# Causal attention block on eight cores: row maxima written into fp16 transpose columns, GpSimd order and query copies changed

## The chip, the cores and the metric

The kernel runs on all 8 cores of one Trainium2 chip. Each core computes a quarter of the query rows of one of the two batches and reads all weights. The metric is device time in microseconds (us) of the slowest core.

## The reference

Only the attention half is touched by the change. Two batches of 512 rows, 512 columns, 32 heads of 16:

```python
h = _layernorm(x) * (1 + ca) + sa                 # sa, ca, ga, ... from silu(c) @ wmod
qkv = h @ qkv_w + qkv_b
q, k, v = jnp.split(qkv, 3, axis=-1)              # 32 heads of 16
q = _rope(q, cos, sin); k = _rope(k, cos, sin)
scores = jnp.einsum('bqhd,bkhd->bhqk', q, k) * scale
scores = scores + (1.0 - causal) * MASK_VAL
probs = jax.nn.softmax(scores, axis=-1)           # max is taken over the keys of each query
ctx = jnp.einsum('bhqk,bkhd->bqhd', probs, v).reshape(b, s, e)
x = x + ga * (ctx @ out_w + out_b)
# then a second layer norm and a feed-forward block, with gate gb
```

## The kernel before

Queries, keys and values are projected with fp32 operands split into a high and a low part (three passes); ScalarE makes the high parts, GpSimd and VectorE the low parts. Rotated queries and keys are stacked in fp16 as four slots of 16 for each head: high, a second copy or low part, and one slot that holds a constant on the key side and the row maximum on the query side. The 32 heads go in eight quads. For a quad, TensorE first computes scores by query (four matmuls), VectorE adds the mask and takes the maximum of each row; the four maxima of the quad are negated and stored as a column of a zeroed fp16 block, TensorE transposes that block, and ScalarE (VectorE for the last quad) copies the row into the query tile. Only then can TensorE compute the scores by key with the maximum subtracted in the same matmul, ScalarE take exponentials, and TensorE sum the contexts. So each quad passes from TensorE to VectorE, back to TensorE, to ScalarE and to TensorE again, and up to two quads overlap. GpSimd runs the rotary additions and the low blocks of the V weights in turn before this, and gates, weights and casts beside it.

Of the kernel before, what the change touches and what calls it, by code (L numbers as in the profile page):

```python
# [11 lines left out]
ALU = mybir.AluOpType  # L12
# [4 lines left out]
P = 128  # L17
B, S, E = 2, 512, 512
H, D = 32, 16
# [6 lines left out]
KB = E // P  # L26
# [40 lines left out]
def adaln_block(nc, x_keys, x_own, qkv_w, qkv_b, out_w, out_b, c1, c2t, w1t, w2t, c_cols, wmod,  # L67
                selectors, rotary, masks, halves, out):
    ctx = ExitStack()
    with ctx:  # L70
        def sb(name, shape, dt=F32, on=ctx):
            return on.enter_context(nc.sbuf_tensor(name, shape, dt))

        def sem(name):
            return ctx.enter_context(nc.semaphore(name))
# [23 lines left out]
        eps_sb = sb("eps_sb", [P, 1])  # L99
        first_root = sb("first_root", [P, 1])  # L100
        moments = sb("moments", [P, TB, 6])
        row_max = sb("row_max", [P, H])
        max_cols = sb("max_cols", [P, 8, P], F16)
        rden = sb("rden", [P, QUADS, 4])
        c1_raw = sb("c1_raw", [P, KB, RANK])
# [22 lines left out]
        kc = sb("kc", [P, TB, H, SLOTS, D], F16, keys)  # L128
# [101 lines left out]
        s_max_clear = sem("max_columns_cleared")  # L230
# [17 lines left out]
        s_pads = sem("paddings_set")  # L248
# [44 lines left out]
        s_q1 = [sem(f"q_copied{i}") for i in range(2)]  # L293
        s_a = sem("scores_by_query")
        s_rm = sem("row_maxima")
        s_m = sem("maxima_stored")
        s_t2 = sem("q_with_max_transposed")
        s_q2 = sem("q_with_max_copied")
        s_b = sem("scores_by_key")
# [27 lines left out]
        MAX_ROW = 2 * D  # L327
# [101 lines left out]
        def _(pool):  # L429
            chain = [0]  # L430

            def link(ins):

                chain[0] += 1
                ins.then_inc(s_pool, 1)
                pool.wait_ge(s_pool, chain[0])
# [1 line left out]
            pool.memset(silu_pad[:, :, :], 0.0).then_inc(s_pads, 1)  # L438

            link(pool.memset(kc[:, :, :, 2, :], 0.0))  # L440
            pool.memset(kc[:, :, :, 2, 0:1], 1.0).then_inc(s_pads, 1)
            pool.memset(qc[:, :, 2, :], 0.0).then_inc(s_pads, 1)
            link(pool.memset(v_sb[:, :, :, D:2 * D], 0.0))
            pool.memset(v_sb[:, :, :, D:D + 1], 1.0).then_inc(s_pads, 1)
# [17 lines left out]
            def weights_low(n, k):  # L462
                pool.wait_ge(s_wqh, n * KB + k + 1)
                pool.tensor_tensor(wq_lo[:, n, k, :], wq_raw[:, n, k, :], wq_hi[:, n, k, :].bitcast(F32), ALU.subtract  # L464
                                   ).then_inc(s_wql_pool, 1)

            def rope_add(u):

                pool.wait_ge(s_rs, u + 1)
                pool.tensor_tensor(rot[:, u % 2, :, :], rot[:, u % 2, :, :], rot2[:, u % 2, :, :], ALU.add).then_inc(s_rope, 1)  # L470

            def add_weighed(i, k):

                slot = MOD_SLOTS[WEIGHED[i]]
                pool.wait_ge(s_weighed, KB * i + k + 1)
                if k > 1:
                    pool.wait_ge(s_added, (KB - 1) * i + k - 1)
                dst = weighed_sum(WEIGHED[i]) if k == KB - 1 else wm[:, slot, 0, :]
                pool.tensor_tensor(dst, wm[:, slot, 0, :], wm[:, slot, k, :], ALU.add).then_inc(s_added, 1)  # L479
# [1 line left out]
            for part, k in POOL_LOW[0:6]:  # L481
                weights_low(part, k)
            for u in range(KQ_UNITS):
                rope_add(u)
                if u < KB:
                    weights_low(*POOL_LOW[6 + u])
            for k in range(1, KB):
                add_weighed(0, k)

# [15 lines left out]
            g = gate_bc[:, 0, :]  # L505
# [244 lines left out]
        def _(dve):  # L750
# [142 lines left out]
            def copy_values(j):  # L893

                u = unit_of["v", j]
                dve.wait_ge(s_qkv, u + 1)
                dve.wait_ge(s_pads, 4)
                dve.tensor_copy(v_sb[:, j, :, 0:D], ps[:, UNIT_BANKS[u], :].rearrange("p (h d) -> p h d", h=H)
                                ).then_inc(s_vev, 1)
# [3 lines left out]
            def row_maximum(w):  # L903
                dve.wait_ge(s_a, w + 1)
                if w % 4 == 2:
                    dve.wait_ge(s_a, w + 2)
                if w == 0:
                    dve.wait_ge(s_masks, 16 * MASKS)
                mask = mask_late if w % 4 < 2 else mask_early
                keys = S if w % 4 < 2 else S // 2  # L910
                dve.tensor_tensor_reduce(masked[:, w % 4, 0:keys], ps[:, BANKS_A[w], COLS_A[w]], mask[:, :], 1.0, LOWEST,  # L911
                                         ALU.add, ALU.max, row_max[:, w:w + 1]).then_inc(s_rm, 1)

            def store_maxima(g):
                dve.wait_ge(s_rm, 4 * (g + 1))
                if g == 0:
                    dve.wait_ge(s_max_clear, 1)
                if g >= 2:
                    dve.wait_ge(s_t2, g - 1)
                dve.tensor_scalar(max_cols[:, 4 * (g % 2):4 * (g % 2) + 4, MAX_ROW], row_max[:, 4 * g:4 * g + 4], -1.0, None,  # L920
                                  ALU.mult).then_inc(s_m, 1)

            def copy_max_row(g):
                dve.wait_ge(s_t2, g + 1)
# [14 lines left out]
            for g in range(QUADS):  # L939
                for w in range(4 * g, 4 * g + 4):  # L940
                    row_maximum(w)
                    if w == 10:
                        copy_values(3)
                store_maxima(g)
                if g == 0:
                    copy_queries(1)
                if g == QUADS - 1:

                    copy_max_row(g)
# [130 lines left out]
            g = gate_bc[:, 1, :]  # L1080
# [15 lines left out]
        def _(pe):  # L1096
# [40 lines left out]
            def qkv(u, ks=range(KB)):  # L1137
                kind, j = UNIT_TILES[u]
                part = PARTS[kind]
                cols = slice(0, S, SHARE) if kind == "q" else slice(j * P, (j + 1) * P)  # L1140
                if ks[0] == 0:

                    if kind == "v" and j == 0:

                        pe.wait_ge(s_rs, 3)
                    if kind == "v" and j == 2:

                        pe.wait_ge(s_rs, 4)
                    if kind == "v" and j == 3:

                        pe.wait_ge(s_kc[0], TB)
                for k in ks:
                    if j == 0:
                        wait_weights(part, k)
                    if u == 0 or (u, k) == (2, 0):
                        pe.wait_ge(s_hlo, 1 if (u, k) == (0, 0) else k + 2)
                    three_passes(pe, ps[:, UNIT_BANKS[u], :], [(h_hi[:, i, cols], h_lo[:, i, cols]) for i in range(KB)],
                                 [(wq_hi[:, part, i, :], wq_lo[:, part, i, :]) for i in range(KB)], [k])
                if ks[-1] == KB - 1:
                    if u == 0:  # L1160
                        pe.wait_ge(s_bias, 1)
                        pe.wait_ge(s_rows, 1)
                    pe.matmul(ps[:, UNIT_BANKS[u], :], part_rows[:, (1, 0, 2)[part], :], bias_parts[:, :], start=False, stop=True,
                              skip_group_check=True).then_inc(s_qkv, 1)
# [61 lines left out]
            V = [unit_of["v", j] for j in range(TB)]  # L1226
# [32 lines left out]
            def scores_by_query(w):  # L1259
                if w % (H // 2) == 0:  # L1260

                    half = w // (H // 2)
                    pe.wait_ge(s_q1[half], 2)
                    pe.wait_ge(s_kc[half], TB)

                if w == 0:
                    pe.wait_ge(s_vcp, 1)
                elif w == 1:
                    pe.wait_ge(s_rs, KQ_UNITS)
                elif w < 4:  # L1270

                    pe.wait_ge(s_vcp, 2)
                else:
                    if w == 6:
                        pe.wait_ge(s_vcp, 3)
                    pe.wait_ge(s_rm, w - 3 if w % 4 < 2 else 4 * (w // 4))

                pair = 2 * (w // 4) + w % 2
                late = w % 4 < 2
                queries = slice(TB // 2, TB) if late else slice(0, TB // 2)  # L1280
                pe.matmul(ps[:, BANKS_A[w], COLS_A[w]], qt2[:, pair, queries, :, :].rearrange("p u h q -> p (u h q)"),  # L1281
                          kt[:, pair, 0:S if late else S // 2], start=True, stop=True).then_inc(s_a, 1)

            def transpose_with_max(g):
                pe.wait_ge(s_m, g + 1)
                if g >= 1:
                    pe.wait_ge(s_q2, g)
                for i in range(4):
                    a, late = i % 2, i < 2
                    at = (g % 2) * 4 * ROWS + a * 2 * ROWS + late * ROWS  # L1290
                    mm = pe.transpose(ps16[BANK_T2][:, at:at + ROWS], max_cols[:, 4 * (g % 2) + i, :], ident16)
                mm.then_inc(s_t2, 1)
# [84 lines left out]

            scores_by_query(0)  # L1380
            scores_by_query(1)
            qkv(V[2], range(2, 3))
            scores_by_query(2)
            qkv(V[2], range(3, KB))
            scores_by_query(3)
            transpose_keys(3, range(1, 2))
            scores_by_query(4)
# [227 lines left out]
```

## Time and profile before

| what | value |
| --- | --- |
| median of 3 runs | 131.42 us (131.1 to 131.83) |
| profiled execution: its time | 131.09 us |
| profiled execution: span of the slowest core (6) | 129.3 us |
| spans of all cores | 126.2 to 129.3 us |
| mean granted TensorE clock, by core | 0.959 (core 6) to 0.987 |
| busy share of the span | TensorE 85%, VectorE 69%, ScalarE 56%, GpSimd 54% |
| chain that ended last | TensorE 56%, VectorE 25%, ScalarE 8%, issue 5%, GpSimd 3% |
| store of the maxima in that chain | 3% of the span |

The span runs from a core's first to its last instruction; the time of the execution is a little longer. The chain is followed back from the last instruction to what released each step, so its shares tell which engine the end waited for; "issue" in it is time in which an engine waited for nothing that the profile shows. PE is TensorE, DVE VectorE, ACT ScalarE and POOL GpSimd. In rows of the timeline, the bracket gives the idle time of the engine ahead of the instruction and what released it.

### The profile page before, as it was taken

What the parts mean: (1) busy time and instruction counts of PE and PEld (TensorE: products, weight loads), DVE (VectorE), ACT (ScalarE), POOL (GpSimd) and SP (SyncE); (2) the same over time, 40 slices, a digit from 0 to 9 for tenths busy, and PEclk for the clock granted to TensorE, in tenths of its full rate; (3) what the DMA queues carried; (4) which work ended last, traced back from release to release, by engine and by line L of the source; (5) the groups of instructions that cost most, each with busy time, mean ns of one, the idle gap of its engine ahead of it and who ended that gap; (6) DMA issues with size and microseconds to landing.
All of it is one profiled execution on the core that took longest, in us unless ns stands there. A gap on an engine that the chain in (4) does not pass through costs nothing.

```text
span 129.3 us, 2453 instructions; the slowest of 8 cores (126.2 to 129.3 us)
## 1 busy us (share of the span) xinstructions
PE 109.6 (85%) x921; PEld 84.3 (65%) x921; DVE 89.0 (69%) x202; ACT 72.4 (56%) x116; POOL 70.2 (54%) x61
## 2 busy tenths in 40 slices
PE   0199789999999697979995389997978999999990
PEld 0198655878977584645673157886644888988880
DVE  1898244999559228799892987578789499991022
ACT  3971685781867997794994428799575000302000
POOL 8993307594998995173999996035994000000000
PEclk9999999999999999999999955999996799999999
DMA  3999999999960000002999999999950000000011
GB/s 103 165 311 316 279 343 337 253 288 247 355 104 10 0 0 3 0 0 65 286 290 270 313 339 328 304 319 258 268 227 4 0 0 5 0 0 0 0 41 41
DMA packets 13255, 20.92 MB, mean 162 GB/s; under 512 B 1542, under 2 KB 4870, under 8 KB 13244
## 3 DMA queue, kind: packets, MB, share of 16 engines
q1 hardware_dynamic: 13088, 20.62, 54.7%
q10 hardware_dynamic: 156, 0.14, 0.4%
q8 instruction: 7, 0.11, 0.4%
q14 instruction: 4, 0.03, 0.1%
HBM read 20.50 MB, written 0.26 MB: 161 GB/s over the span
## 4 chain that ended last, share of the span: by engine, by line
PE 56%; DVE 25%; ACT 8%; issue 5%; POOL 3%; ACTq 1%; DVEq 0%
PE ps L1519 9%; PE ps L350 5%; PE ps L1281 5%; PE ps L352 4%; PE ps L351 4%; PE ps L1341 4%; PE ps L1311 4%; PE ps L1374 3%; DVE max_cols L920 3%; DVE wq_lo L850 2%; POOL rot L470 2%; PE ps L1102 2%; PE ps L1121 2%; ACT wm L573 2%; DVE stats L793 2%
## 5 line engine op out<-in xcount | busy, mean ns | idle before, releaser
L464 POOL TENSOR_TENSOR wq_lo<-wq_raw,wq_hi 128x512 fp32r<-128x512 f32 x10 | 14.7, 1483 | 9.5 <-ACT wq_hi L578 9.5
L350 PE MATMUL ps<-wq_hi,h_lo 128*128 128x512 f32 x36 | 15.8, 440 | 1.2 <-POOL wq_lo L464 1.2
L352 PE MATMUL ps<-wq_hi,h_hi 128*128 128x512 f32 x36 | 14.2, 395 | 0.0
L351 PE MATMUL ps<-wq_lo,h_hi 128*128 128x512 f32 x36 | 14.1, 392 | 0.0
L673 ACT ACTIVATE probs<-ps 128x512 f32<-128x512 f32 (+1 forms) x16 | 11.1, 704 | 4.7 <-PE ps L1317 4.6
L1202 PE MATMUL ps<-silu_pad 128*128 128x128 f32 x46 | 7.5, 330 | 6.1 <-DVE silu_pad L769 6.1
L1519 PE MATMUL ps<-w,hid_t 128*128 128x256 f32 x56 | 12.4, 379 | 0.0
L1281 PE MATMUL ps<-kt,qt 128*128 128x512 f16 (+1 forms) x32 | 11.0, 358 | 1.6 <-DVE row_max L911 0.9
L1519 PEld LDWEIGHTS ps<-w,hid_t 128*128 128x128 f32 x56 | 10.5, 190 | 1.3
L1202 PEld LDWEIGHTS ps<-silu_pad 128*128 128x128 f32 x46 | 7.0, 240 | 6.5 <-DVE silu_pad L769 6.1
L530 POOL TENSOR_TENSOR w_lo<-w,w_hi_later 128x512 fp32r<-128x512 f32 (+1 forms) x9 | 9.5, 1089 | 2.5 <-ACT w_hi_later L687 2.5
L911 DVE CUSTOM_DVE_ANT_0 masked<-ps,mask_late 128x512 bf16<-128x512 f32 x16 | 10.4, 683 | 0.5 <-PE ps L1281 0.5
L719 ACT ACTIVATE hid_t<-ps 128x512 f32<-128x512 f32 (+1 forms) x4 | 2.1, 543 | 14.9 <-PE ps L1505 14.9
L911 DVE CUSTOM_DVE_ANT_0 masked<-ps,mask_early 128x256 bf16<-128x256 f32 x16 | 6.2, 422 | 5.0 <-PE ps L1281 4.9
L479 POOL TENSOR_TENSOR wm<-wm 128x512 f32<-128x512 f32 x5 | 6.7, 1344 | 5.2 <-ACT wm L573 4.9
L350 PEld LDWEIGHTS ps<-wq_hi,h_lo 128*128 128x128 f32 x36 | 7.3, 203 | 3.4 <-POOL wq_lo L464 1.6
L1341 PE MATMUL ps<-probs,v_sb 128*32 128x128 f32 (+3 forms) x256 | 8.1, 250 | 1.4 <-issue 1.4
L470 POOL TENSOR_TENSOR rot<-rot 128x512 f32<-128x512 f32 x5 | 7.8, 1564 | 2.2 <-DVE rot L863 2.2
L352 PEld LDWEIGHTS ps<-wq_hi,h_hi 128*128 128x128 f32 x36 | 7.2, 201 | 1.4
L1341 PEld LDWEIGHTS ps<-probs,v_sb 128*32 128x32 f32 x256 | 5.4, 115 | 4.1 <-issue 2.9
L920 DVE TENSOR_SCALAR max_cols<-row_max 128x4 f16<-128x4 f32 x8 | 7.8, 978 | 0.3
L1311 PE MATMUL ps<-qt,kt 128*128 128x256 f16 (+3 forms) x64 | 7.9, 254 | 0.0
(165 smaller groups left out, 282.2 us busy)
## 6 DMA issues: line engine op xcount, KB each, us to landing
wm<-in_wmod SPq DMA_DIRECT2D x4, 1024.0 KB, 13.7
w<-in_w1t SPq DMA_DIRECT2D x3, 1024.0 KB, 13.2
w<-in_w2t SPq DMA_DIRECT2D x3, 1024.0 KB, 17.2
wm<-in_wmod SPq DMA_DIRECT2D x4, 512.0 KB, 9.6
wq_raw<-in_qkv_w SPq DMA_DIRECT2D x2, 1024.0 KB, 12.6
xk<-in_x_keys SPq DMA_DIRECT2D x4, 256.0 KB, 5.0
wq_raw<-in_qkv_w SPq DMA_DIRECT2D x4, 256.0 KB, 9.7
ow<-in_out_w SPq DMA_DIRECT2D x1, 1024.0 KB, 10.4
```

What stands on the lines that cost most here:

```text
L350: eng.matmul(out_ap, l_lo, r_hi, start=k == 0, stop=False, skip_group_check=True)
L351: eng.matmul(out_ap, l_hi, r_lo, start=False, stop=False, skip_group_check=True)
L352: mm = eng.matmul(out_ap, l_hi, r_hi, start=False, stop=k == len(lhs) - 1, skip_group_check=True)
L464: pool.tensor_tensor(wq_lo[:, n, k, :], wq_raw[:, n, k, :], wq_hi[:, n, k, :].bitcast(F32), ALU.subtract).then_inc(s_wql_pool, 1)
L673: act.activation(probs[:, g % 2, cols], src, ACT.Exp).then_inc(s_e, 1)
L911: dve.tensor_tensor_reduce(masked[:, w % 4, 0:keys], ps[:, BANKS_A[w], COLS_A[w]], mask[:, :], 1.0, LOWEST, ALU.add, ALU.max, row_max[:, w ...
L920: dve.tensor_scalar(max_cols[:, 4 * (g % 2):4 * (g % 2) + 4, MAX_ROW], row_max[:, 4 * g:4 * g + 4], -1.0, None, ALU.mult).then_inc(s_m, 1)
L1202: pe.matmul(ps[:, bank, 0:KB * STRIP], silu_cols, silu_cols, start=True, stop=True)
L1281: pe.matmul(ps[:, BANKS_A[w], COLS_A[w]], qt2[:, pair, queries, :, :].rearrange("p u h q -> p (u h q)"), kt[:, pair, 0:S if late else S // ...
L1311: pe.matmul(ps_all[:, at:at + 2 * n], kt[:, 2 * g + a, j * P:(j + 1) * P], qt2[:, 2 * g + a, j:TB, :, :].rearrange("p u h q -> p h u q"), ...
L1341: mm = pe.matmul(ps[32 * quad:32 * quad + 32, BANKS_CTX[part], c0 + OWN * j:c0 + ROWS], v_sb[:, j, 4 * g + quad, :], probs[:, g % 2, at:at ...
L1519: mm = pe.matmul(ps[:, BANKS_Y[half], 0:E // 2], hid_t[:, m, :], w2[:, m, c0:c1], start=m == 0, stop=m == MB - 1, skip_group_check=True)
```

## The change

The masked reduction of VectorE writes its maximum straight into the fp16 column that is transposed; the separate store with its negation is gone, and the constant on the key side turns from 1 to -1 instead. The semaphore of the store goes too: transposes wait for the reductions, and reductions of later quads wait for the transpose that last read their column. GpSimd makes each low block of V ahead of a rotary addition instead of behind it. The second copy of queries on VectorE stands behind the maxima of the second quad (index 1) instead of the first. On TensorE the third step of V tile 2 stands ahead of the first scores by query, the fourth ahead of the third scores; and the transpose of the maxima waits for the copy two quads back instead of one.

```diff
-        row_max = sb("row_max", [P, H])
...
-            pool.memset(kc[:, :, :, 2, 0:1], 1.0).then_inc(s_pads, 1)
+            pool.memset(kc[:, :, :, 2, 0:1], -1.0).then_inc(s_pads, 1)
...
             for u in range(KQ_UNITS):
-                rope_add(u)
                 if u < KB:
                     weights_low(*POOL_LOW[6 + u])
+                rope_add(u)
...
+                if w == 0:
+                    dve.wait_ge(s_max_clear, 1)
+                if w % 4 == 0 and w >= 8:
+                    dve.wait_ge(s_t2, w // 4 - 1)
                 mask = mask_late if w % 4 < 2 else mask_early
                 keys = S if w % 4 < 2 else S // 2
                 dve.tensor_tensor_reduce(masked[:, w % 4, 0:keys], ps[:, BANKS_A[w], COLS_A[w]], mask[:, :], 1.0, LOWEST,
-                                         ALU.add, ALU.max, row_max[:, w:w + 1]).then_inc(s_rm, 1)
-
-            def store_maxima(g):
-                dve.wait_ge(s_rm, 4 * (g + 1))
-                if g == 0:
-                    dve.wait_ge(s_max_clear, 1)
-                if g >= 2:
-                    dve.wait_ge(s_t2, g - 1)
-                dve.tensor_scalar(max_cols[:, 4 * (g % 2):4 * (g % 2) + 4, MAX_ROW], row_max[:, 4 * g:4 * g + 4], -1.0, None,
-                                  ALU.mult).then_inc(s_m, 1)
+                                         ALU.add, ALU.max, max_cols[:, w % 8, MAX_ROW:MAX_ROW + 1]).then_inc(s_rm, 1)
...
-                store_maxima(g)
-                if g == 0:
+                if g == 1:
                     copy_queries(1)
...
             def transpose_with_max(g):
-                pe.wait_ge(s_m, g + 1)
-                if g >= 1:
-                    pe.wait_ge(s_q2, g)
+                pe.wait_ge(s_rm, 4 * (g + 1))
+                if g >= 2:
+                    pe.wait_ge(s_q2, g - 1)
...
+            qkv(V[2], range(2, 3))
             scores_by_query(0)
             scores_by_query(1)
-            qkv(V[2], range(2, 3))
+            qkv(V[2], range(3, KB))
             scores_by_query(2)
-            qkv(V[2], range(3, KB))
             scores_by_query(3)
```

## Rows read from the trace of the kernel before

**Rows 1.** Timeline, 41 to 56 us: start, duration, engine, line, [idle before <-releaser].

```profile
41.87 1.27 POOL L464 TENSOR_TENSOR wq_lo<-wq_raw,wq_hi 128x512 fp32r<-128x512 f32 x1
...
43.19 0.50 PE L350 MATMUL ps<-wq_hi,h_lo 128*128 128x512 f32 x1 [1.17 <-POOL wq_lo L464]
...
53.69 1.41 DVE L889 COPY qt<-ps 64x1024 f16<-64x1024 f16 x2
...
55.89 0.39 PE L1281 MATMUL ps<-kt,qt 128*128 128x512 f16 x1 [0.88 <-DVE row_max L911]
```

**Rows 2.** Timeline, 70 to 76 us, VectorE, GpSimd and TensorE.

```profile
70.81 3.97 POOL L518 TENSOR_TENSOR c_parts<-c_raw,c_parts 32x1792 fp32r<-32x1792 f32 x1
...
71.20 3.62 DVE L920 TENSOR_SCALAR max_cols<-row_max 128x4 f16<-128x4 f32 x1
...
74.87 0.61 PE L1291 MATMUL ps<-halves_sb,max_cols 128*128 128x128 f16 x4 [2.73 <-DVE max_cols L920]
```

**Rows 3.** Windows by stage: stretch, us, busy per engine, granted clock (PEclk), DMA share.

```profile
76.00:85.00 9.00, 9.00 (x149) 7.14 (x145) 5.62 (x19) 6.29 (x12) 3.81 (x4) 0.71 1.00 314
```

More of the change, by code:

```diff
@@ L295, in adaln_block @@
         s_rm = sem("row_maxima")
-        s_m = sem("maxima_stored")
         s_t2 = sem("q_with_max_transposed")
```

## The prediction

> Where the change acts the kernel is bound by the hand-over of each quad between TensorE and VectorE, and just before it by GpSimd. Three terms lie on the path that sets the end.
>
> First, the last low block of V is made at 41.87 us, behind a rotary addition, and TensorE stands 1.17 us for it [rows 1]. One place earlier it finishes before it is needed, and the last rotary addition follows sooner as well. I count 1.0 us. The first V block should fit into GpSimd's idle time before the first rotary addition, so keys are not delayed.
>
> Second, the query copy of 1.41 us stands between the maxima of the first two quads, and TensorE waits 0.88 us for a maximum behind it [rows 1]. Moved back a quad it is still needed soon, so I count only 0.3 us.
>
> Third, and largest: the store of four maxima takes 3.62 us, ending just as GpSimd's 3.97 us subtraction ends, and TensorE waits 2.73 us for it [rows 2]. This looks like VectorE being held off while GpSimd works on SBUF; the reduction's own write of the maximum has no such second step. That wait goes. Behind it the granted clock is 0.71 while TensorE is busy for all 9.00 us [rows 3]; without the idle stretch most of the fall should go, for about 1.5 us. Sum on this core: 1.0 + 0.3 + 2.7 + 1.5 = 5.5 us. The other cores' spans are up to 3 us shorter and probably gain less, so the slowest core after will be another, and I take 4.6 us off the median.
>
> The strongest way to a slower result: the moved query copies are held off by GpSimd's additions as the store was, by 3 us, and the V block delays the first rotary addition and all keys by a further 1.3 us, while ScalarE limits the later quads anyway, for 132.5 us.
>
> Predicted: 126.8 us, range 124.6 to 129.6; chance of faster 0.89, same 0.06, slower 0.05.

## The result and the profile after

The changed kernel took 127.13 us (median of 4 runs, 126.84 to 127.95) against 131.58 us for the kernel before on the same chip (131.1 to 131.83): ratio 0.966, 95% interval 0.962 to 0.970. Ratios and intervals, here and below, go by fast runs alone and medians by all runs, so a ratio can differ from the quotient of two medians. The profiled execution took 127.06 us; its slowest core, again core 6, spans 125.3 us, the others 120.6 to 124.1 us.

The page of the kernel after: the span, the busy times, the granted clock by slice, and the chain by engine.

```profile
span 125.3 us, 2443 instructions; the slowest of 8 cores (120.6 to 125.3 us)
...
PE 108.4 (87%) x921; PEld 84.3 (67%) x921; DVE 81.0 (65%) x194; ACT 72.0 (57%) x116; POOL 71.4 (57%) x61
...
PEclk9999999999999999999999599996899999999999
...
PE 55%; DVE 17%; ACT 11%; issue 8%; DMA 4%; POOL 2%; ACTq 0%; DVEq 0%
```

VectorE lost 8.0 us of work (89.0 before), about the 7.8 us of the eight stores. In the chain its share fell from 25% to 17%, while "issue", waiting with no cause in the profile, rose from 5% to 8%.

First the stretch of [rows 1]. Windows of core 6 before, then after: stretch, length, busy time of each engine, granted clock, DMA share, GB/s.

```profile
30.00:50.00 20.00, 18.14 (x125) 14.64 (x123) 11.95 (x18) 15.34 (x19) 17.43 (x13) 1.00 0.41 105
50.00:62.00 12.00, 11.01 (x80) 7.44 (x80) 10.35 (x34) 8.08 (x13) 5.40 (x6) 1.00 0.13 34
```

```profile
30.00:50.00 20.00, 19.28 (x131) 15.72 (x130) 13.16 (x19) 15.50 (x20) 17.42 (x13) 1.00 0.42 105
50.00:62.00 12.00, 11.96 (x122) 8.16 (x121) 10.54 (x38) 10.26 (x17) 7.73 (x7) 1.00 0.29 71
```

TensorE idles 2.85 us in these 32 us before (1.86 and 0.99) and 0.76 us after (0.72 and 0.04). It was the bound here, and nearly all its idle time is gone: 2.1 us. The timeline after, with the places that answer to [rows 1]:

```profile
38.08 1.73 POOL L462 TENSOR_TENSOR wq_lo<-wq_raw,wq_hi 128x512 fp32r<-128x512 f32 x1
...
45.72 1.40 DVE L868 TENSOR_TENSOR qc<-rot,qc 128x512 f16<-128x512 f32 x1 [1.75 <-ACT qc L619]
...
47.23 0.61 PE L1185 MATMUL ps<-halves_sb,qc 128*128 128x128 f16 x8 [0.67 <-DVE qc L868]
...
49.34 0.61 PE L1273 MATMUL ps<-kt,qt 128*128 128x512 f16 x2
...
53.86 1.40 DVE L887 COPY qt<-ps 64x1024 f16<-64x1024 f16 x2
54.22 1.28 POOL L477 TENSOR_TENSOR wm<-wm 128x512 f32<-128x512 f32 x1 [2.24 <-ACT wm L571]
...
56.60 0.40 PE L1283 MATMUL ps<-halves_sb,max_cols 128*128 128x128 f16 x4
```

The last V block is ready at 39.8 us, not 43.1; the first scores come at 49.34 us (50.07 before); neither they nor the later scores show an idle bracket; and the second transpose of maxima starts at 56.60 us, 2.46 us earlier than before (59.06). The moved copies run beside a GpSimd addition and still take 1.40 us (1.41 before). What TensorE still idles is mostly one new wait: 0.67 us for the rotated queries `qc`, whose VectorE instruction takes 1.40 us here and took 0.69 us before.

Then the stretch of [rows 2], after:

```profile
67.80 0.41 PE L1333 MATMUL ps<-probs,v_sb 128*32 128x128 f32 x3 [2.26 <-issue]
...
68.33 3.98 POOL L516 TENSOR_TENSOR c_parts<-c_raw,c_parts 32x1792 fp32r<-32x1792 f32 x1
...
69.27 0.09 DVE L913 DVE_READ_ACCUMULATOR2_ANT max_cols<- 128x1 f16 x1
...
71.60 0.49 PE L1283 MATMUL ps<-halves_sb,max_cols 128*128 128x128 f16 x4
...
84.17 0.72 PE L1333 MATMUL ps<-probs,v_sb 128*32 128x128 f32 x26 [2.89 <-issue]
```

The maximum now lands in its fp16 column by a readout of 0.09 us in the middle of GpSimd's subtraction, and the sixth transpose waits for no store. But TensorE twice stands still with no released cause, for 2.26 and 2.89 us; this core before had 1.44 us of the first and none of the second. At the eighth transpose it was 5.8 us ahead (76.46 against 82.28), at the end 4.0.

The windows that answer to [rows 3] with their neighbours, before (for 76 to 85 us see [rows 3]), then after:

```profile
62.00:76.00 14.00, 9.83 (x168) 6.15 (x165) 11.19 (x29) 9.39 (x16) 13.43 (x8) 0.94 0.98 293
...
85.00:93.00 8.00, 7.33 (x105) 6.01 (x106) 6.52 (x15) 7.41 (x15) 5.41 (x4) 1.00 0.99 283
93.00:105.00 12.00, 10.44 (x56) 6.92 (x49) 9.59 (x22) 4.21 (x11) 5.40 (x7) 0.86 0.22 79
```

```profile
62.00:76.00 14.00, 11.74 (x206) 8.47 (x203) 7.68 (x30) 9.90 (x17) 13.51 (x9) 0.88 0.98 298
76.00:85.00 9.00, 6.02 (x146) 4.81 (x134) 4.66 (x10) 8.95 (x17) 4.62 (x5) 1.00 1.00 316
85.00:93.00 8.00, 8.00 (x42) 5.32 (x41) 4.62 (x14) 2.42 (x7) 5.85 (x5) 0.79 0.94 273
93.00:105.00 12.00, 11.18 (x58) 8.59 (x59) 11.01 (x25) 3.41 (x9) 2.59 (x3) 1.00 0.12 45
```

The fall of the clock at 76 to 85 us is gone from there, but two others follow TensorE's two idle stretches. A later fall, from 93 to 105 us before (0.86), has no counterpart after (1.00). It lies around the second layer norm. TensorE's timeline there, before, then after:

```profile
92.68 1.92 PE L1102 MATMUL ps<-wm,silu_pad 128*32 128x512 f32 x16
...
97.14 0.44 PE L1463 MATMUL ps<-selectors_sb,xn 128*128 128x128 f32 x2 [1.11 <-DVE xn L1001]
...
101.61 0.48 PE L350 MATMUL ps<-w_hi_first,h_lo 128*128 128x512 f32 x1
```

```profile
90.99 1.92 PE L1094 MATMUL ps<-wm,silu_pad 128*32 128x512 f32 x16
...
97.60 0.48 PE L348 MATMUL ps<-w_hi_first,h_lo 128*128 128x512 f32 x1
```

Core 6 is 1.7 us ahead at the first of these places and 4.0 us ahead at the last, the first matmul of the feed-forward block.

### The profile page after: what moved, and what is told of

Its sections match the earlier page's. It is cut to its first block, busy times and chain, and to the rows that moved or that the text cites. A ratio compares the mean times of both kernels' runs of the same rounds, so it can differ in the third digit from the quotient of the medians.

```text
span 125.3 us, 2443 instructions; the slowest of 8 cores (120.6 to 125.3 us)
## 1 busy us (share of the span) xinstructions
PE 108.4 (87%) x921; PEld 84.3 (67%) x921; DVE 81.0 (65%) x194; ACT 72.0 (57%) x116; POOL 71.4 (57%) x61
## 4 chain that ended last, share of the span: by engine, by line
PE 55%; DVE 17%; ACT 11%; issue 8%; DMA 4%; POOL 2%; ACTq 0%; DVEq 0%
PE ps L1511 10%; PE ps L1333 5%; PE ps L1273 5%; PE ps L348 4%; PE ps L1366 4%; PE ps L1303 4%; PE ps L350 4%; PE ps L349 4%; DMA bias_raw<-in_qkv_b 4%; DVE wq_lo L848 3%; POOL rot L468 2%; PE ps L1094 2%; ACT wm L571 2%; DVE stats L791 2%; PE ps L1117 2%
## 5 line engine op out<-in xcount | busy, mean ns | idle before, releaser
L528 POOL TENSOR_TENSOR w_lo<-w,w_hi_later 128x512 fp32r<-128x512 f32 (+1 forms) x9 | 10.4, 1180 | 5.6 <-ACT w_hi_later L685 5.6
L1333 PE MATMUL ps<-probs,v_sb 128*32 128x96 f32 (+3 forms) x256 | 8.2, 246 | 5.2 <-issue 5.2
L1273 PE MATMUL ps<-kt,qt 128*128 128x512 f16 (+1 forms) x32 | 10.5, 349 | 0.1
L349 PEld LDWEIGHTS ps<-wq_lo,h_hi 128*128 128x128 f32 x36 | 7.3, 203 | 0.8
L626 ACT ACTIVATE kt<-ps 128x1024 f16<-128x1024 f16 x8 | 7.7, 1027 | 0.1
L468 POOL TENSOR_TENSOR rot<-rot 128x512 f32<-128x512 f32 x5 | 7.3, 1463 | 0.8 <-DVE rot L861 0.6
```

The costliest lines, as they stand in the source:

```text
L349: eng.matmul(out_ap, l_hi, r_lo, start=False, stop=False, skip_group_check=True)
L528: pool.tensor_tensor(w1_lo[:, k, at:at + cols], w1[:, k, at:at + cols], w1_hi(n, k).bitcast(F32), ALU.subtract).then_inc(s_w1l_pool, 1)
L1333: mm = pe.matmul(ps[32 * quad:32 * quad + 32, BANKS_CTX[part], c0 + OWN * j:c0 + ROWS], v_sb[:, j, 4 * g + quad, :], probs[:, g % 2, at:at ...
```

## Why the store lasted so long: what the trace before already shows

Timeline of the kernel before, two of the eight stores:

```profile
57.09 1.29 POOL L479 TENSOR_TENSOR gate_bc<-wm 128x512 f32<-128x512 f32 x1
57.16 1.24 DVE L920 TENSOR_SCALAR max_cols<-row_max 128x4 f16<-128x4 f32 x1
...
66.67 0.18 DVE L920 TENSOR_SCALAR max_cols<-row_max 128x4 f16<-128x4 f32 x1
```

The first ends at 58.40, GpSimd's addition at 58.38. The store of 3.62 us [rows 2] ends at 74.82, GpSimd's subtraction at 74.78. Stores that start with no GpSimd instruction running, or just as one ends, take 0.18 us, as the second row of VectorE above. So a store is held until the GpSimd instruction that is running ends, and sometimes longer: on the other seven cores the second quad's store took 1.70 us, to the end of the GpSimd memset that follows the addition. The Trainium skill, "SBUF — State Buffer", section "Who interferes with whom", says that a VectorE instruction in a mode that takes two ports contends with GpSimd for a shared pair, that whoever issues first has it for its whole instruction, and that the other "fully blocks". The ends above agree; that the store runs in such a mode is not shown.

On all eight cores of the kernel before, in the profiled execution, the sixth transpose therefore starts at 74.76 to 74.87 us, whatever happened ahead of it. TensorE waits between 0.34 and 2.73 us for the store there; core 6, from which the prediction took its 2.73 us, waits longest.

## The experiments

Theory: the removed store, held by GpSimd, is the larger part of the gain. Rivals: the changed order is; or the order is worth nothing.

**Both orders alone, the store stays.**

```diff
# the kernel before, with
+                    weights_low(*POOL_LOW[6 + u])     # ahead of
                 rope_add(u)
+                if g == 1:                            # instead of g == 0
                     copy_queries(1)
+            qkv(V[2], range(2, 3))                    # ahead of scores_by_query(0)
+            qkv(V[2], range(3, KB))                   # ahead of scores_by_query(2)
```

> The kernel before with the two changes of order alone (V low blocks ahead of rotary additions; second query copies and the two V steps moved); the store of the maxima stays. Main theory, that the store is held until the running GpSimd instruction ends: the first five transposes of maxima come 1.4 to 2.5 us earlier, but the sixth still waits for the end of GpSimd's long subtraction, which itself comes about 2.4 us earlier, near 72.4 us; time near 129.1 us, ratio 0.982. Rival that the gain is nearly all the removed store: not under 130.8 us. Rival that the gain is the order: near 127.5 us.

Measured: 128.26 us against 131.12; ratio 0.972 (0.963 to 0.981). Second transposes at 56.59 to 56.91 us on all cores. The sixth starts at 72.40 to 72.71 us on all cores: GpSimd's subtraction starts at 68.3 us, not 70.8, since its inputs come earlier too, and the store still ends with it. That mechanism came as expected, but the time was 0.8 us lower, between the theory's 129.1 us and the 127.5 us of the rival that the order is the gain.

**The maxima alone, both orders stay.**

```diff
# the kernel before, with
-        max into row_max[:, w:w + 1]; store_maxima(g): max_cols <- -1 * row_max
+        max into max_cols[:, w % 8, MAX_ROW:MAX_ROW + 1]; key constant -1
+            transposes wait for s_rm, and for s_q2 two quads back
```

> The kernel before with the maxima written straight into the fp16 column and the store gone; both orders stay as before. Main theory: the sixth transpose no longer waits for the end of GpSimd's subtraction and comes at 71 to 72.5 us instead of 74.8 on all cores; time near 128.5 us, ratio 0.977. Rival that the gain is nearly all the removed store: near 127.3 us. Rival that the gain is the order: near 131 us.

Measured: 130.41 us against 131.12; ratio 0.987 (0.972 to 1.001). The sixth transposes start at 71.62 to 74.49 us instead of about 74.8: five cores, at 72.86 to 74.49 us, miss the expected stretch, after waits of TensorE of 2.16 to 2.70 us. The theory expected 128.5 us; the time came near the 131 us of the rival that the order is the gain. The two intervals overlap, but all four runs with the order alone (127.69 to 128.57 us) lie below all four with the maxima alone (129.53 to 133.1 us). So the theory falls, and with it the rival that the order is worth nothing: the order is the larger part of the gain.

**GpSimd's long subtraction in four pieces, the store stays.**

```diff
# the kernel before, with
-            pool.tensor_tensor(c2_parts[third, :], c2_raw[third, :], ..., ALU.subtract)
+            for i in range(4): pool.tensor_tensor(c2_parts[third, cut(i)], ...)   # 448 columns each
```

> The kernel before with GpSimd's one subtraction of 32x1792 cut into four of 32x448, nothing else. Main theory (the store is held for as long as the GpSimd instruction that is running): the longest store falls from 2.5 to 3.6 us to at most 1.3 us, the sixth transpose comes 1 to 2.5 us earlier, and the time falls to about 129.5 us, with the store still there. Rival (the store costs by its own instruction and semaphores, or is held until GpSimd has no work left): a store of 2.5 us or more stays, and the time stays at 131.5 us.

Timeline of the slowest core:

```profile
72.16 4.41 POOL L520 TENSOR_TENSOR c_parts<-c_raw,c_parts 32x448 fp32r<-32x448 f32 x4
...
73.37 1.05 DVE L923 TENSOR_SCALAR max_cols<-row_max 128x4 f16<-128x4 f32 x1
```

The store that had lasted 2.5 to 3.6 us is now 0.2 to 1.1 us on the eight cores, so the running instruction is what holds it. (The longest store is now the second quad's, 1.7 us, held by other GpSimd instructions, above the 1.3 us expected.) Yet the time was 130.58 us; ratio 0.997 (0.991 to 1.002), not the 129.5 us expected: the sixth transposes came at 73.2 to 74.8 us on six of eight cores, now behind TensorE's own waits of 2.2 to 3.1 us. Shortening a 2.7 us wait bought nothing that shows in the time: another wait lay underneath it, and in this execution it was longer than before (1.4 to 2.5 us there).

**The V low blocks ahead of the rotary additions, alone.**

> The kernel before with the V low blocks ahead of the rotary additions alone. If that order is worth what the trace shows, TensorE's wait of 1.17 us for the last V block goes, the first scores come about 0.7 us earlier, GpSimd's long subtraction too, and the time is 130.9 us (ratio 0.995). If the early gain comes from the query copies, the time stays within 0.3 us of 131.5.

The edit is the first line of the diff above. The first scores start at 49.34 to 49.53 us (50.07 before on core 6) and the second transposes at 58.34 to 58.54 us (58.97 to 59.07 before; 0.64 us in the median of the cores). Time 130.58 us against 131.12; ratio 0.990 (0.975 to 1.005): too wide an interval to judge by itself. Where TensorE no longer waits 1.17 us for the V block, it now waits 0.66 us for `qc` further on, which is why 0.64 us is left of it.

**The query copies and the two V steps, alone.**

> The kernel before with the second query copies behind the second quad's maxima and the two V steps of TensorE moved ahead of the scores; GpSimd's order and the store stay. With the V low order alone the second transpose of maxima came 0.6 us earlier, with both orders 2.4 us. Theory that the copies and V steps carry most of the early gain: second transpose near 57.2 us (before 59.0), time near 129.4 us. Rival that they need the earlier V block: second transpose at 58.4 us or later, time 130.6 us or more.

The edit is the rest of that diff. The second transposes start at 57.21 to 57.52 us, 1.77 us earlier than before in the median of the cores. Time 128.74 us against 130.76; ratio 0.987 (0.983 to 0.992). The time came 0.7 us under what was expected, and at 1.77 and 0.64 us the two parts add up to the 2.4 us of both.

**Loads held back, without and with the store.** Two kernels: the changed one, and the one with both orders and the store. In both, the loads behind the first block of w1 wait until the third quad's contexts are summed.

```diff
                 if n == 1:
+                    sp.wait_ge(s_pv, 3)
                     sp.dma_start(ow[:, :, :], ...)
```

> The changed kernel, with all weight loads behind the first block of w1 held back until the third quad's contexts are summed (near 67 us); the same loads, later. Theory that TensorE's waits for no released cause at the context matmuls are its instruction packets queued behind these loads, and that they eat what the removed store frees: the first such wait falls from 0.6 to 2.3 us to 0.4 us or less on all cores, the sixth transpose comes at 67.2 to 68.0 us on all (68.5 to 71.6 without the hold); the later wait, where loads run, stays at 1 to 3 us. Time 1 to 1.5 us under the changed kernel unless the loads then come too late. Rival that these waits have nothing to do with the loads: the first one stays at 0.6 to 2.3 us.

> The kernel before with both changes of order, the store still there, and the same loads held back in the same way. Theory that the store's hold is hidden by TensorE's own wait in the kernel without the load hold: the first such wait falls to 0.4 us or less, but the sixth transpose stays at 72.4 us, because the store still ends with GpSimd's subtraction; so the sixth transposes of the two kernels with held loads differ by over 4 us (2.5 us without), and their times by about 3 us (about 1.1 us without). Rival: the two times differ by no more than 1.5 us.

Windows of the slowest core of the changed kernel, at the place of TensorE's first wait without the hold (after, core 6) and with it:

```profile
62.00:67.00 5.00, 3.54 (x65) 2.44 (x62) 2.62 (x10) 4.61 (x8) 4.67 (x5) 1.00 0.97 275
```

```profile
62.00:67.00 5.00, 5.00 (x103) 3.68 (x103) 3.69 (x17) 4.90 (x9) 4.75 (x4) 1.00 0.13 48
```

With the DMA share at 0.13 instead of 0.97 TensorE is busy for all 5.00 us: the first wait is gone on all cores, and the sixth transposes start at 67.48 to 67.86 us. The second wait, where the loads run again, stays at 0.2 to 4.0 us. In the other kernel, with the loads running there too, it is 0.4 to 2.3 us on three cores and absent on five. So no long wait of this kind was seen without the loads, but the loads do not make it every time. The store was expected to hold the sixth transpose in the other kernel; it held the seventh instead, since the sixth quad had passed before GpSimd's subtraction began. Timeline with the store and held loads, then without the store:

```profile
67.71 0.39 PE L1292 MATMUL ps<-halves_sb,max_cols 128*128 128x128 f16 x4
72.45 0.40 PE L1292 MATMUL ps<-halves_sb,max_cols 128*128 128x128 f16 x4 [1.88 <-DVE max_cols L921]
75.08 0.40 PE L1292 MATMUL ps<-halves_sb,max_cols 128*128 128x128 f16 x4 [0.55 <-DVE max_cols L921]
```

```profile
67.74 0.39 PE L1284 MATMUL ps<-halves_sb,max_cols 128*128 128x128 f16 x4
70.43 0.39 PE L1284 MATMUL ps<-halves_sb,max_cols 128*128 128x128 f16 x4
72.64 0.39 PE L1284 MATMUL ps<-halves_sb,max_cols 128*128 128x128 f16 x4
```

With TensorE's first wait out of the way the store costs 2.0 us at the seventh transpose and 2.4 us at the eighth on these slowest cores, 2.2 and 3.2 us in the median of the cores. The times missed what was expected: 130.40 us (ratio 0.998, 0.994 to 1.003) without the store and 130.34 us (0.998, 0.993 to 1.003) with it. The loads came too late and set both ends, as ScalarE's timeline without the store shows:

```profile
90.35 2.50 ACT L686 ACTIVATE w_hi_later<-w 128x512 fp32r<-128x512 f32 x5 [6.63 <-DMA w<-in_w1t]
```

So this pair shows the mechanism, but not what the store would be worth in time if TensorE did not wait for itself.

The other kernels with the store show what brings it under the long subtraction. Five cores in three of them (subtraction cut in four, V low blocks alone, query copies and V steps alone) had a first wait of 0 to 0.89 us; there the sixth store was issued before the subtraction began, and the sixth transpose came at 69.6 to 70.7 us. Wherever the first wait was 1.14 us or longer, the store fell into the subtraction.

## Why the time came out as forecast, and why its terms did not

The forecast was 126.8 us and 127.13 was measured, but the number is luck: two errors cancel. The forecast gave the order of work 1.3 us (1.0 for GpSimd's order, 0.3 for the moved query copies) and the removed store 4.2 us (2.7 for TensorE's wait, 1.5 for the clock). By the medians the runs gave the order 2.9 us and the removed store, on top of it, 1.1 us.

**The main cause of the gain is the changed order.** With both changes of order alone (GpSimd makes the low blocks of V before the rotary additions; VectorE's second query copies and two steps of TensorE's V projection change place), the store of the maxima still there, the kernel took 128.26 us against 131.12 (ratio 0.972, 0.963 to 0.981). With the store removed alone it took 130.41 us (ratio 0.987, 0.972 to 1.001). Together they took 127.13 us against 131.58 (0.966, 0.962 to 0.970).

**GpSimd's order** (forecast: 1.0 us, since TensorE stood 1.17 us for the last V block). The mechanism is right. The block came at 39.8 us, not 43.1, and the first rotary addition was not delayed (31.37 against 31.43 us). The size was 0.64 us at the second transpose of maxima, because a new wait took its place: TensorE stood 0.67 us for the rotated queries from VectorE.

**The query copies** (forecast: 0.3 us, because the copies only move and are needed soon). This step failed: the term was mis-sized. With the copies and the two V steps moved alone, the second transpose came 1.77 us earlier and the ratio was 0.987 (0.983 to 0.992). Two idle stretches of TensorE went: 0.88 us in which it waited for a maximum behind the copies, and 0.76 us ahead of the first scores, which a V step now fills. The forecast did not count the V step at all. TensorE idled 2.85 us from 30 to 62 us before, and 0.76 us after. In a stretch where TensorE is that full, what it no longer idles is passed on: what depends on it, GpSimd's gate work among it, moved forward by 2.4 to 2.5 us, and with it even the end of the store that was still held.

**The store** (forecast: TensorE's wait of 2.7 us goes). That the store is held while GpSimd works was right: with GpSimd's 3.97 us subtraction cut in four, the store fell from 2.5 to 3.6 us to 0.2 to 1.1 us. That the wait would go into the time was wrong. That same kernel, with the hold nearly gone, took 130.58 us (ratio 0.997, 0.991 to 1.002). The 2.7 us was also the longest of the eight cores' waits; the shortest was 0.34 us. Under the hold lay other waits of TensorE, in the middle of its context matmuls, with nothing in the profile to release them. They are also what brought the store under GpSimd's long subtraction: on five cores of other kernels with the store, where the first of them was 0.89 us or shorter, and on all eight when the weight loads were held back and it was gone, the sixth quad's store was issued before the subtraction. In the profiled kernel before, the store let all cores go at one moment, 74.8 us, so whatever a core had waited before was hidden. Spans in profiled executions, us:

| kernel | fastest core | median | slowest core |
| --- | --- | --- | --- |
| before | 126.2 | 127.5 | 129.3 |
| both orders, store kept | 123.7 | 125.6 | 126.4 |
| store removed, orders kept | 124.9 | 125.7 | 127.9 |
| both | 120.6 | 122.4 | 125.3 |

On top of the order, removing the store takes 3.2 us off the median core but 1.1 us off the slowest, and only the slowest counts. In the mean of the runs that the ratios compare it is 2.2 and 1.2 us. The transposes of the sixth quad's maxima start at 72.4 to 72.7 us on all cores with both orders and the store, and at 68.5 to 71.6 us without it. In the changed kernel core 6, the slowest, has the largest sum of such waits (2.26 and 2.89 us); core 2, the second slowest, the next (1.99, 0.68 and 1.55).

**The clock** (forecast: most of the fall to 0.71 goes, for 1.5 us). This step failed where it was made. From 62 to 93 us the granted clock, weighted by the windows, was 0.889 before (14 us at 0.94, 9 at 0.71, 8 at 1.00) and 0.892 after (0.88, 1.00, 0.79). The fall moved to behind the idle stretches that took the store's place. The slowest core did gain from the clock elsewhere, which was not forecast: from 93 to 105 us it rose from 0.86 to 1.00, and the matmuls between the second layer norm and the feed-forward block took 2.30 us instead of 3.27. With a wait of 1.11 us for VectorE that went just before, this core gained 2.3 of its 4.0 us there. It is a matter of this core: the median core's span shrank by 5.1 us, of which it had 5.0 us at the eighth transpose.

**The way to a slower result** was that GpSimd would hold the moved copies by 3 us. It did not come about: they take 1.40 us with a GpSimd addition running beside them.

Open is what the removed store would be worth without TensorE's own waits. With the weight loads held back the first of these waits vanished, and the store then cost 2.2 and 3.2 us at the seventh and eighth transposes in the median of the cores; but the late loads set the end of both kernels at about 130.4 us.

## What to carry to other kernels

Add up the idle time of the engine that is nearly full in a stretch, by its cause, before counting a large single wait elsewhere: removing 2.1 us of TensorE's idle time here gave most of the gain, as what lay behind it moved too. Before counting a wait that many cores end at the same moment, look on each core at what it waited for just ahead of it; a common release hides those waits, and the slowest core shows them once it is gone. When a sum comes out right, still run its parts alone.

## What the runs showed of the hardware

TensorE's waits with no cause in the profile go with the weight loads, but not every time. In the changed kernel it waited 0.6 to 2.3 us in the third quad's context matmuls with the DMA share at 0.95 to 0.99, and not at all there on any core when the loads were held back (share 0.01 to 0.13). But two cores, of other kernels with the store in place, did not wait there although the loads ran (share 0.97 and 0.98). In the DMA view of core 6 after, a packet of 0.02 MB on a queue of kind "instruction" lies between 64 and 65 us, ahead of the wait from 65.54 us, and another between 81 and 82 us, where the wait from 81.28 us begins; a third, between 72 and 73 us, comes with no such wait on this core. That these packets are TensorE's next instructions, queued behind the loads, is inferred and not shown: with the loads held back, such packets come as well, without a wait. The Trainium skill, "Runtime: NRT & Kernel Launch", section "Instruction fetch mechanics", says that an engine fetches its next 16 KiB block of instructions by its own DMA queue while it runs, at a cost that is "mostly hidden". If these waits are that cost, up to 4.0 us of one were not hidden here with the loads running; that they are is not shown.

VectorE's reduction writes its maximum into a strided fp16 column with a readout of 0.08 to 0.09 us that GpSimd does not hold, where a separate store of four elements in each partition took 0.18 to 3.6 us in the kernel before.
